# Attention inside a fused decoder: the value products of the former group in one piece instead of two

**Profiler page.** One profiled execution on the slowest core, in us unless ns is written; L12 is line 12 of the kernel. 1 busy time (PEld: TensorE's weight loads), 2 busy tenths in 40 slices (PEclk: granted clock), 3 DMA queues, 4 the chain that ended last, 5 costly groups with the idle time before them and its releaser, 6 DMA issues.

```text
span 398.5 us, 6468 instructions
## 1 busy us (share of the span) xinstructions
PE 373.2 (94%) x2394; PEld 242.8 (61%) x2394; DVE 284.4 (71%) x770; ACT 224.7 (56%) x312; POOL 142.5 (36%) x264
## 2 busy tenths in 40 slices
PE   8998999999999999999979999999898798999991
PEld 7575766676665766666444566474653545758761
DVE  6886677668777778788476616457298979998576
ACT  7655565566665566567613430684889885234430
POOL 7722223332332422347232102202016042668851
PEclk9999999999999999999998999999999899999998
DMA  3525744267777612200000000000000000000012
GB/s 96 173 74 163 247 142 147 71 203 164 167 167 170 214 59 61 61 1 2 0 2 1 1 2 2 0 2 0 0 0 2 1 0 2 1 1 2 0 27 80
DMA packets 16440, 24.93 MB, mean 63 GB/s; under 512 B 2315, under 2 KB 6539, under 8 KB 16408
## 3 DMA queue, kind: packets, MB, share of 16 engines
q1 hardware_dynamic: 16408, 24.51, 21.9%
HBM read 17.17 MB, written 7.34 MB: 61 GB/s over the span
## 4 chain that ended last, share of the span: by engine, by line
PE 68%; DVE 18%; ACT 7%; issue 4%; POOL 2%; POOLq 0%; DVEq 0%
PE ps L1453 13%; PE ps L1285 10%; PE ps L1461 9%; PE ps L1308 9%; PE ps L1263 7%; PE ps L1473 4%; PE ps L1317 2%; PE ps L1276 2%; ACT probs L613 2%; DVE hid L1086 2%; DVE negmax L775 2%; PE ps L1293 1%; PE ps L1203 1%; DVE negmax L778 1%; DVE negmax L772 1%
## 5 line engine op out<-in xcount | busy, mean ns | idle before, releaser
L613 ACT ACTIVATE probs<-ps 128x1024 f32<-128x1024 f32 x80 | 81.9, 1024 | 61.0 <-PE ps L1285 60.3
L1285 PE MATMUL ps<-qm,km 128*128 128x512 f32 (+3 forms) x256 | 59.6, 345 | 3.8 <-DVE negmax L776 2.1
L395 POOL TENSOR_SCALAR_AFFINE_SELECT probs<-probs 128x256 f32<-128x256 f32 (+1 forms) x80 | 36.2, 453 | 73.0 <-ACT probs L613 73.0
L1263 PE MATMUL ps<-km,qm 128*128 128x512 f32 (+3 forms) x256 | 60.0, 346 | 0.7 <-POOL vx L383 0.5
L1285 PEld LDWEIGHTS ps<-qm,km 128*128 128x128 f32 x256 | 39.0, 189 | 19.4 <-issue 9.6
L1263 PEld LDWEIGHTS ps<-km,qm 128*128 128x128 f32 x256 | 40.6, 189 | 13.1 <-issue 6.1
L1453 PE MATMUL ps<-tiles,rw 128*128 128x512 f32 x96 | 45.2, 599 | 0.5 <-DVE xc L1064 0.5
L1308 PE MATMUL ps<-probs,vx 128*32 128x256 f32 (+3 forms) x512 | 41.9, 439 | 0.2
L772 DVE TENSOR_REDUCE negmax<-ps 128x2 f32<-128x1024 f32 x32 | 38.9, 1219 | 3.2 <-PE ps L1270 2.5
L775 DVE TENSOR_REDUCE negmax<-ps 128x2 f32<-128x768 f32 x32 | 30.6, 955 | 11.5 <-PE ps L1276 10.8
L1461 PEld LDWEIGHTS ps<-rw,hid 128*128 128x128 f32 x256 | 31.3, 200 | 5.0 <-ACT hid L729 1.6
(11 more groups left out here) (188 smaller groups left out, 668.6 us busy)
## 6 DMA issues: line engine op xcount, KB each, us to landing
qm<-qk_stacks SPq DMA_DIRECT2D x14, 384.0 KB
qk_stacks<-qk_hi SPq DMA_DIRECT2D x16, 256.0 KB, 5.2
tw_sb<-in_tw SPq DMA_DIRECT2D x8, 512.0 KB, 7.0
km<-qk_stacks SPq DMA_DIRECT2D x56, 48.0 KB
rw<-in_restw SPq DMA_DIRECT2D x4, 664.5 KB, 4.8
qk_stacks<-qk_lo SPq DMA_DIRECT2D x8, 256.0 KB, 5.1
xs<-in_x SPq DMA_DIRECT2D x4, 256.0 KB, 3.5
out<-tiles SPq DMA_DIRECT2D x4, 256.0 KB, 2.3
```

The source lines that it names most:

```text
L395: pool.affine_select(out=v[:, :, 0:P], in_=v[:, :, 0:P], pattern=[[0, n], [1, P]], compare_op=ALU.is_ge, fill=0.0, base=0, channel_multipl ...
L613: act.activation(probs[:, G % 2, u * UNIT:(u + 1) * UNIT].rearrange("p (a n) -> p a n", a=2), bank(2 * slots["keys", G, u], 2), ACT.Exp, s ...
L1263: pe.matmul(s[:, c:c + w], qm[:, n, 0, i * P:(i + 1) * P], km[:, n * HG + j, 0:w], start=(c % 512 == 0), stop=False)
L1285: last = pe.matmul(s[:, c:c + w], km[:, n * HG + j, i * P:(i + 1) * P], qm[:, n, 1, T - w:T], start=True, stop=True)
```

**Timings so far.**

| | us |
|---|---|
| median of 3 runs | 402.4 (402.38 to 402.43) |
| profiled execution, its own time | 400.23 |
| span of the profiled execution | 398.5 |
| TensorE (PE) busy | 373.2 (94%) |
| VectorE (DVE) busy | 284.4 (71%) |
| ScalarE (ACT) busy | 224.7 (56%) |
| GpSimd (POOL) busy | 142.5 (36%) |

**Reference program.**

```python
c_kv = x @ W_dkv.T
q = (x @ W_dq.T @ W_uq.T).reshape(B, T, nh, hs).transpose(0, 2, 1, 3)
q_lat = jnp.einsum('bhtd,hdl->bhtl', q, k_eff)
attn = jnp.einsum('bhtl,bsl->bhts', q_lat, c_kv) / math.sqrt(hs)
attn = jnp.where(causal_mask[None, None], -jnp.inf, attn)
attn = jax.nn.softmax(attn, axis=-1)
ctx = jnp.einsum('bhts,bsl->bhtl', attn, c_kv)
y = jnp.einsum('bhtl,hld->bhtd', ctx, v_eff).transpose(0, 2, 1, 3).reshape(B, T, C)
```

**Change tried.** Before, the value products of group `G - 1` stood in two places of TensorE's program for group `G`: tiles 0 and 1 behind the second score unit, and tiles 3 and 2 behind the third transposed unit. After it, all four stand in one place, between the second transposed unit and the fourth score unit. The products, their order among themselves and their waits are the same, and no other engine's program is changed. The groups 1 to 14 go through this code; the first has no former group, and the last has a function of its own.

```diff
                 s_unit(G + 1, 1)
-                if G > 0:
-                    values(G - 1, VALUE_TILES[0:2])
                 pe.wait_ge(S["rows_ready"], G + 1)
                 t_unit(G, 0)
...
                 s_unit(G + 1, 2)
                 t_unit(G, 1)
                 if not last and g == 0:
                     norm_piece(b + 1, 6)
+                if G > 0:
+                    values(G - 1, VALUE_TILES).then_inc(S["av_psum"], 1)
                 s_unit(G + 1, 3)
                 t_unit(G, 2)
-                if G > 0:
-                    values(G - 1, VALUE_TILES[2:]).then_inc(S["av_psum"], 1)
                 if not last and g == 0:
                     q_piece(b + 1, 6)
```

**Estimate beforehand.** TensorE was taken to set the pace, busy all but 0.01 of 10.08 us per group. Stalls of 0.77 (perhaps 0.1 more) and 0.32, less a switch, gave about 1.1 us in 14 groups: 402.4 + 14.6 = 417.0 us, between 410 and 421.

**Effect.** New time over old: 1.0201, so slower.

| | before | after |
|---|---|---|
| median, us | 402.41 (402.38 to 405.01, 4 runs) | 410.54 (409.66 to 414.89, 4 runs) |
| ratio, 95% interval | | 1.0201 [1.0143, 1.0259] |
| span of the profiled execution, us | 398.5 | 408.4 |
| TensorE (PE) busy, us | 373.2 | 374.1 |

The same kernel varies by some microseconds ahead of the loop over groups and behind it: the transposes of the row maxima (L1293) of group 1 start between 30.7 and 34.7 us in the traces of this case, though nothing is changed ahead of them. So the traces are compared over the loop alone, from these transposes of group 1 to those of group 15. The timelines of TensorE (start, duration) give both ends, and the borders of the groups between; first before, then after.

A forecast was written before the change was run, and what follows sets the result against it.

The forecast's parts named there:

- The first stall: Before the first transposed unit, without values TensorE waits for ScalarE's row-maxima copy: 0.77 us, perhaps 0.1 more for a weight load.
- The second stall: Before the transposes of the finished values, TensorE waits for ScalarE's exponential and copy of those values: about 0.32 us.
- The values in their new place hide nothing that was exposed.: Between second transposed unit and fourth score unit, the moved values cover no exposed wait, so nothing is gained there.
- 1.8 us of waits for maxima: TensorE's few waits for row maxima, 1.8 us in all, may absorb a little of the loss.
- One switch to and from the narrow value products saved: With the values in one place, TensorE saves one switch to and from narrow products per group: at most 0.1 us.
- Fourteen times 1.1 us: Each of the 14 groups with moved calls loses about 1.1 us, 15 us in all; groups with projection pieces differ.
- The rival that named about 400.5 us: ScalarE runs far ahead; waits for copy, transposes and maxima and a switch per group vanish; chance of faster 0.04.

**Why the prediction was right in direction and cause, and nearly twice too large.**

**The main cause.** The kernel became slower (402.4 to 410.5 us) because the first piece of value products no longer stands between the second score unit and the first transposed unit. There it filled the time in which ScalarE first finishes the exponential of the former group's last unit (1.02 us) and then copies the row maxima (0.59 us); the transposed unit needs that copy. Without it TensorE idles about 0.75 us in a plain group: in all 14 groups the transposed unit now starts 0.05 or 0.06 us after the end of the copy, where before it started 0.92 us or more after it. Moving the first piece alone made the loop over groups 7.06 us longer, of 7.52 with the whole change; putting all of the values in one piece into that first place gave 402.39 us, no slower than before. Idle products of about 0.65 us put into the gap of the changed kernel left its plain group at 10.85 us, so the gap is real.

**The first stall, forecast 0.77 us, perhaps 0.1 more for a weight load.** Without the first values TensorE comes to the first transposed unit before ScalarE has copied the row maxima; this step held. The way from the second score unit to the first transposed unit took 0.77 us before, the values not counted, and takes 1.54 after: 0.77 us. The 0.1 us did not show in any run. It is ScalarE's chain of both operations that counts, not the copy's place behind the exponential: with the copy placed ahead of the exponential the plain group stayed at 10.82 us, and TensorE waited one unit later, for the exponential.

**The second stall, forecast 0.32 us in front of the transposes of the finished values.** These wait for ScalarE's copy of the finished values, which the second piece had covered. From the third transposed unit to the transposes, the values not counted, it takes 2.37 us instead of 2.06: 0.31. The wait is the one forecast: in all 14 groups the transposes now start 0.05 or 0.06 us after the end of that copy, where before they started 0.50 us after it or a little more in the nine plain groups. The stall itself is 0.43 us, more than forecast: 0.12 us is saved where the third transposed unit is no longer followed by values (0.60 us to the next unit instead of 0.72). A wait that the prediction did not have lies inside of this stall and adds nothing to it: the fourth transposed unit now comes before VectorE has the maxima of the fourth score unit and starts 0.29 us later behind the score unit ahead of it, which leaves 0.14 us for the copy. With all the values in the first place, where that unit starts at most 0.04 us later in most plain groups, nearly the whole stall stands in front of the transposes (0.40 us).

**"The values in their new place hide nothing that was exposed."** This step failed: it put at nothing what the four value products cover between the second transposed unit and the fourth score unit. The third transposed unit had been waiting 0.25 us for the maxima of its predecessor in the bank, and up to 0.7 us in the groups that project keys and values (0.82 from start to start: 1.61 us behind the score unit, now 0.79). The values now stand ahead of it and cover that. It was in the trace before: 1.03 us from the score unit to this one, against 0.78 when it does not wait, and idle weight loads. TensorE's matmul rows, busy 10.07 of 10.08 us, hid it, and the prediction took them for the whole truth; it counted 1.8 us of waits for maxima between 48 and 199 us, where over the same stretch the weight loads of the transposed units stood idle for 4.7 us, 11 times, for the maxima of one line (L776) alone. With the second piece alone moved there, a group that projects went from 12.76 to 11.84 us, and the time did not change (402.91 us, 1.0001 [0.9957, 1.0045]).

**One switch to and from the narrow value products saved, forecast at most 0.1 us.** All the values in one piece take 2.29 us against 1.64 and 0.78 in two: 0.13 us less. The 0.12 named above, which the 0.31 already holds, comes on top, so this term was too small. A plain group's sum is 0.77 + 0.31 - 0.25 - 0.13 = 0.70, and with small steps 0.75, where the prediction had 1.1.

**Fourteen times 1.1 us.** The prediction took one plain group's loss for each of the 14 groups. They are not alike. Of the nine plain ones eight lost 0.67 to 0.81 us each, and one 0.09: there TensorE waits 0.4 to 0.5 us for GpSimd (L383) ahead of the second score unit in both kernels, so ScalarE's chain had little left to expose. The two that normalise the next sequence lost about 1.44 each, since the second transposed unit now waits up to 0.96 us for maxima that VectorE makes only after the normalisation; the first values had covered most of that wait, and at most 0.23 us was left. The three that project keys and values gained 0.27 to 0.57. The sum over the loop is 7.5 us, where 14 times 1.1 is 15.4: about 4.9 us of the difference is the plain group's 0.75 instead of 1.1, and about 3.0 that the groups are not alike. The measured 8.1 us (5.8 to 10.4 by its interval) lies in the forecast's range, 410 to 421 us, at its low end. That it lies inside is partly luck: with the loop's 7.52 us alone it would have been 409.9. The rival that named about 400.5 us, in which ScalarE is so far ahead that nothing waits for it, did not come about; its own sum (1.8 us of waits and a switch of 0.1 in each of 14 groups) would have given about 399.

**What stays open.** Whether the second piece is better in the new place by the 1.75 us that one loop showed: its measured time, with an interval of 0.45% to either side, does not tell. And no run settles the remaining 0.05 us of the plain group; 0.04 of it stands where the values now are (0.64 us from the second transposed unit to the next score unit, the values not counted, instead of 0.60).

**What to carry to other kernels.**

Where an engine goes through its work in program order, as TensorE's rows do here, independent work is worth the wait it stands in front of: 1.64 us of value products were worth 0.77 us in one place. Before such work is moved, list the waits at both places: what finishes while it runs at the old one, and what the instructions behind the new one still wait for. Read short waits from the weight loads and from start-to-start distances of equal units, and do the sum for each kind of group, not for the plain one times the count.

**What the runs showed of the hardware.**

A 128x128 fp32 product with 128 columns leaves two matmul rows, and five in a line took 1.09 us at a granted clock of 1.00, where 0.55 was expected.

The part ahead of the loop varies by more than 3 us between executions. In the trace with the first piece alone moved, the first weights arrived later (TensorE waited 0.57 us for them and went on at 5.82 us, not at 5.21) and for a while products took well over one and a half times as long, 1.92 against 1.10 us for one pair, before anything of the change had run. The granted clock of both stretches reads 1.00, so it does not show why. Start-up of a trace of the kernel before, then of that one:

```profile
5.21 1.42 PE L1210 MATMUL ps<-aw 32*128 32x128 f32 x6
...
9.35 1.10 PE L1234 MATMUL ps<-a_xT,wk_T 128*128 128x512 f32 x2
```

```profile
5.82 1.78 PE L1210 MATMUL ps<-aw 32*128 32x128 f32 x6 [0.57 <-DMA aw<-in_attnw]
...
12.02 1.92 PE L1234 MATMUL ps<-a_xT,wk_T 128*128 128x512 f32 x2
```
